# Attention with a running maximum: the shift's transpose in the scores' banks, later stack loads, diagonal masks by TensorE

## The diff under test

Three things change. The transpose of the shift (the negated maximum) takes a place in the rotation of the three banks of the pieces, and no longer one in the two slots of the halves; the semaphores of the pieces count it as one more use. The stacks of units 1, 2 and 3 are loaded in the attention block, no longer at the end of the first block. The masks of the diagonal are added in PSUM by up to four matmuls of 33 columns for each tile, with a constant mask and the identity; VectorE takes a plain maximum, and the strip, its memset and its load are gone.

```diff
-                    for u in range(STACKS):
-                        load_stack(sp, part_k, part_q, u, qst, kst, stack_in[u])
+                    load_stack(sp, part_k, part_q, 0, qst, kst, stack_in[0])
...
+    SHIFT_AT = 3
+    before_shift = [pieces_by(u + 1, SHIFT_AT - 1) if u + 1 < UNITS else pieces_by(u, EXTRA) for u in range(UNITS)]
+    def shift_use(u):
+        return before_shift[u] + u
+    def piece_use(n):
+        return n + sum(first <= n for first in before_shift)
...
+                load_stack(sp, part_k, part_q, 1, qst, kst, stack_in[1])
+                load_stack(sp, part_k, part_q, 2, qst, kst, stack_in[2])
                 shift(0)
+                load_stack(sp, part_k, part_q, 3, qst, kst, stack_in[3])
...
+                        for g in range(4):
+                            first = 128 * t + 32 * g - j0
+                            c0, c1 = max(first, 0), min(first + 33, 512)
+                            if c0 < c1:
+                                rows = slice(32 * g, 32 * g + 32)
+                                ins = pe.matmul(o[rows, c0:c1], m_main[:, rows], eye[:, c0 - first:c1 - first],
+                                                start=False, stop=True, skip_group_check=True)
...
                 def turn_shift(u):
-                    e = shift_use(u)
+                    m = shift_use(u)
                     pe.wait_ge(shift_done, u + 1)
-                    take_slot(e)
-                    pe.transpose(slot(e)[0:2 * TILES, 0:64].bitcast(BF16),
-                                 nhl[:, u, :, :].rearrange("p k y -> p (k y)"), eye) \
-                        .then_inc(slot_ready[e % SLOTS], 1)
+                    if m >= 3:
+                        pe.wait_ge(piece_taken, m - 2)
+                    pe.transpose(piece(m)[0:2 * TILES, 0:64].bitcast(BF16),
+                                 nhl[:, u, :, :].rearrange("p k y -> p (k y)"), eye).then_inc(piece_ready, 1)
...
-                    if half in (t // 8, (t + 1) // 8):
-                        at = STRIP_DIAGONAL - (128 * t - 1024 * half)
-                        dve.tensor_tensor_reduce(out=masked_scores[:, e % SLOTS, :], in0=slot(e),
-                                                 in1=strip[:, at:at + 1024], scale=1.0, scalar=-3.0e38,
-                                                 op0=ALU.add, op1=ALU.max, accum_out=dst) \
-                            .then_inc(slot_taken[e % SLOTS], 1)
-                    else:
-                        dve.tensor_reduce(dst, slot(e), AX.X, ALU.max).then_inc(slot_taken[e % SLOTS], 1)
+                    dve.tensor_reduce(dst, slot(e), AX.X, ALU.max).then_inc(slot_taken[e % SLOTS], 1)
```

More of the change, by code:

```diff
@@ L41 @@
 SLOTS = 2
-STRIP_DIAGONAL = T * 128 // 2 - 128
 GROUP = 4
@@ L69, in constants @@
     low = p % 32
-    masks = np.stack([np.eye(128), np.where((c <= low + 1) & (c < 32), NEG, 0)], 1).astype(bf)
-    at, row = np.meshgrid(np.arange(129), np.arange(128))
-    diagonal = np.where(((at > row) & (at < 32 * (row // 32) + 32)) | (at == row + 1), NEG, 0).astype(np.float32)
+    masks = np.stack([np.eye(128), np.where((c <= low + 1) & (c < 32), NEG, 0),
+                      np.where((c > low) & (c < 33), NEG, 0)], 1).astype(bf)
     no_next = np.zeros((128, T), np.float32)
     no_next[127, T - 1] = NEG
-    return {"turn": turn, "key_stack": key_stack, "masks": masks, "diagonal": diagonal, "no_next": no_next,
+    return {"turn": turn, "key_stack": key_stack, "masks": masks, "no_next": no_next,
             "eye": np.eye(128, dtype=np.float32)}
@@ L165, in program @@
         banks = ctx.enter_context(nc.psum_tensor("banks", [128, 8, 512], F32))
-        masks = sb("masks_sb", [128, 2, 128], BF16)
+        masks = sb("masks_sb", [128, 3, 128], BF16)
         eye32 = sb("eye32", [128, 128], F32)
@@ L188, in program @@
         urow = sb("urow", [128, C], F32, until_finish)
-        strip = sb("strip", [128, 2048], F32, until_finish)
         in_w = sem("in_w")
@@ L207, in program @@
         xb_in = sem("xb_in")
-        strip_clear = sem("strip_clear")
         fixed_in = sem("fixed_in")
@@ L285, in _ @@
                         if c == 1:
-                            pe.wait_ge(in_rest, 144)
+                            pe.wait_ge(in_rest, 128)
                         if c >= 1:
@@ L298, in _ @@
                     act.dma_start(w2[:, C:2 * C], a["L0_attn_Wv"]).then_inc(in_rest, 16)
-                    act.wait_ge(strip_clear, 1)
-                    act.dma_start(strip[:, STRIP_DIAGONAL:STRIP_DIAGONAL + 129], a["diagonal"]).then_inc(in_rest, 16)
                     act.dma_start(masks[:], a["masks"]).then_inc(in_rest, 16)
@@ L360, in _ @@
                 def _(pool):
-                    pool.memset(strip[:], 0.0).then_inc(strip_clear, 1)
                     for c in range(4):
@@ L374, in program @@
         attention(nc, ctx, a, out, banks, masks, eye32, nat, mx, nshift, xb, part_k, part_q, xb_in, borow, wguT, wdT,
-                  o_raw, zprod, qst, kst, stack_in, urow, strip, no_next, in_rest, fixed_in, until_finish)
+                  o_raw, zprod, qst, kst, stack_in, urow, no_next, in_rest, fixed_in, until_finish)
 def attention(nc, ctx, a, out, banks, masks, eye32, nat, mx, nshift, xb, part_k, part_q, xb_in, borow, wguT, wdT,
-              o_raw, zprod, qst, kst, stack_in, urow, strip, no_next, in_rest, fixed_in, until_finish):
-    eye, m_extra = masks[:, 0, :], masks[:, 1, :]
+              o_raw, zprod, qst, kst, stack_in, urow, no_next, in_rest, fixed_in, until_finish):
+    eye, m_extra, m_main = masks[:, 0, :], masks[:, 1, :], masks[:, 2, :]
     def sb(name, shape, dt, scope=ctx):
@@ L403, in attention @@
     shift_kept = sem("shift_kept")
-    score_ready = sem("score_ready")
-    exp_done = sem("exp_done")
+    piece_ready = sem("piece_ready")
+    piece_taken = sem("piece_taken")
     masked = sem("masked")
@@ L423, in attention @@
     v_staged = sem("v_staged")
-    SHIFT_AT = 3
     EXTRA = 2 * TILES
-    def turn_start(u):
-        return 10 * u - (u > 0)
     def half_use(u, i):
-        return turn_start(u) + i + (u > 0 and i >= SHIFT_AT)
-    def shift_use(u):
-        return turn_start(u + 1) + (SHIFT_AT if u + 1 < UNITS else 0)
+        return (EXTRA + 1) * u + i
     FIRST_AT = 6
@@ L467, in attention @@
         et = sb("et", [128, ETS, QB], F32, att)
-        masked_scores = sb("masked_scores", [128, 2, 1024], BF16, att)
         neg = sb("neg", [128, UNITS, TILES], F32, att)
@@ L482, in shift @@
                     r = u % STACKS
-                    e = shift_use(u)
-                    sp.wait_ge(slot_taken[e % SLOTS], e // SLOTS + 1)
+                    sp.wait_ge(piece_taken, shift_use(u) + 1)
                     for v in range(2):
                         sp.dma_start(qst[SHIFT_ROW:SHIFT_ROW + 2, r, v, :], shT[:, u % 2, :]).then_inc(shift_in[r], 16)
+                load_stack(sp, part_k, part_q, 1, qst, kst, stack_in[1])
+                load_stack(sp, part_k, part_q, 2, qst, kst, stack_in[2])
                 shift(0)
+                load_stack(sp, part_k, part_q, 3, qst, kst, stack_in[3])
                 for u in range(UNITS):
@@ L492, in _ @@
                     if u + STACKS < UNITS:
-                        sp.wait_ge(score_ready, PIECES * (u + 1))
+                        sp.wait_ge(piece_ready, piece_use(PIECES * u + T) + 1)
                         load_stack(sp, part_k, part_q, u + STACKS, qst, kst, stack_in[u % STACKS])
@@ L561, in scores @@
                         pe.wait_ge(shift_in[r], 32 * (u // STACKS + 1))
-                    if n >= 3:
-                        pe.wait_ge(exp_done, n - 2)
-                    o = piece(n)
+                    m = piece_use(n)
+                    if m >= 3:
+                        pe.wait_ge(piece_taken, m - 2)
+                    o = piece(m)
                     if p < T:
@@ L581, in scores @@
                                                 skip_group_check=True)
-                    ins.then_inc(score_ready, 1)
+                    ins.then_inc(piece_ready, 1)
                 def values(n):
@@ L587, in values @@
                     g = n % ETS
-                    pe.wait_ge(exp_done, n + 1)
+                    pe.wait_ge(piece_taken, piece_use(n) + 1)
                     pe.wait_ge(masked, masked_by(n))
@@ L638, in exps @@
                 def exps(n):
-                    act.wait_ge(score_ready, n + 1)
+                    m = piece_use(n)
+                    act.wait_ge(piece_ready, m + 1)
                     if n >= ETS:
                         act.wait_ge(pv_done, n - ETS + 1)
-                    act.activation(et[:, n % ETS, :], piece(n), ACT.Exp, scale=SCALE).then_inc(exp_done, 1)
+                    act.activation(et[:, n % ETS, :], piece(m), ACT.Exp, scale=SCALE).then_inc(piece_taken, 1)
                 def copy_shift(u):
-                    e = shift_use(u)
-                    act.wait_ge(slot_ready[e % SLOTS], e // SLOTS + 1)
+                    m = shift_use(u)
```

(8 more changed lines are left out.)

## The program it belongs to

```python
term1 = einsum('bhqd,bhkd->bhqk', Q, K)
term2 = einsum('bhqd,kd->bhqk', Q, r)
term3 = einsum('hd,bhkd->bhk', u, K)[:, :, None, :]
term4 = einsum('hd,kd->hk', v, r)[None, :, None, :]
scores = (term1 + term3 + _rel_shift(term2 + term4)) / sqrt(dk)
attn = softmax(scores, axis=-1)          # 2048 x 2048 for each head
out = einsum('bhqk,bhkd->bqhd', attn, V)
x = layernorm(x + out @ Wo + bo)
x = layernorm(x + ffn(x))
```

## The kernel as it stood

| | |
|---|---|
| Median of 3 runs | 1055.91 us (1055.64 to 1057.45) |
| Time of the profiled execution | 1057.22 us |
| Span of the profiled execution | 1055.5 us |
| TensorE matmul busy, whole span | 860.3 us (82%) |
| VectorE busy, whole span | 813.7 us (77%) |
| ScalarE busy, whole span | 740.2 us (70%) |
| Between 400 and 600 us: TensorE / VectorE / ScalarE busy | 191.2 / 169.5 / 171.6 us |
| Granted TensorE clock between 400 and 600 us | 1.00 of full speed |

### One profiled run, no edit

One profiled execution on the slowest core, in us unless ns is written; L12 is line 12 of the kernel. 1 busy time (PEld: TensorE's weight loads), 2 busy tenths in 40 slices (PEclk: granted clock), 3 DMA queues, 4 the chain that ended last, 5 costly groups with the idle time before them and its releaser, 6 DMA issues. The chain is left out here.

```text
span 1055.5 us, 50106 instructions
## 1 busy us (share of the span) xinstructions
PE 860.3 (82%) x21425; PEld 604.8 (57%) x21425; DVE 813.7 (77%) x1225; ACT 740.2 (70%) x1374; POOL 288.1 (27%) x1002
## 2 busy tenths in 40 slices
PE   5726999999999999999999999999999985433352
PEld 2402666666666666666666667666666664222232
DVE  4328888888888888888888888888888853588884
ACT  4503888888888888888888888888888872323322
POOL 3224223322222322222222222223222241212121
PEclk9756999999999999999999999999999997666775
DMA  8630111221111211112211122111222100000000
GB/s 237 204 100 3 49 49 51 56 59 53 49 50 56 57 56 50 49 53 54 59 52 49 50 58 57 54 50 49 54 56 59 29 3 3 1 0 0 11 10 20
DMA packets 38969, 54.23 MB, mean 51 GB/s; under 512 B 8920, under 2 KB 30360, under 8 KB 38552
## 3 DMA queue, kind: packets, MB, share of 16 engines
q1 hardware_dynamic: 35840, 48.86, 16.8%
q10 hardware_dynamic: 2912, 2.19, 0.8%
HBM read 44.98 MB, written 5.77 MB: 48 GB/s over the span
## 5 line engine op out<-in xcount | busy, mean ns | idle before, releaser
L642 ACT ACTIVATE et<-banks 128x512 f32<-128x512 f32 x1088 | 645.5, 599 | 117.6 <-PE banks L571 71.6
L571 PE MATMUL banks<-qst,kst 98*32 98x512 bf16 (+3 forms) x4864 | 408.2, 348 | 0.0
L696 DVE CUSTOM_DVE_ANT_0 masked_scores<-banks,strip 128x1024 bf16<-128x1024 f32 x272 | 333.2, 1225 | 90.5 <-PE banks L525 74.0
L597 PE MATMUL banks<-et,vst 128*32 128x128 f32 x8704 | 340.3, 273 | 8.0 <-ACT o_raw L655 5.2
L701 DVE TENSOR_REDUCE mx<-banks 128x1 f32<-128x1024 f32 x240 | 294.0, 1225 | 52.8 <-PE banks L525 26.1
L597 PEld LDWEIGHTS banks<-et,vst 128*32 128x32 f32 x8704 | 246.6, 110 | 77.4 <-ACT et L642 15.4
L519 PE MATMUL banks<-kst,qst 96*32 96x512 bf16 (+13 forms) x2560 | 188.0, 342 | 38.6 <-PEq L226 20.1
L525 PE MATMUL banks<-kst,qst 96*32 96x512 bf16 (+11 forms) x2496 | 188.8, 349 | 20.2 <-DVE mx L696 13.7
L571 PEld LDWEIGHTS banks<-qst,kst 98*32 98x32 bf16 x4864 | 146.7, 97 | 37.7 <-ACT et L642 2.0
L519 PEld LDWEIGHTS banks<-kst,qst 96*32 96x32 bf16 x2560 | 66.2, 97 | 90.2 <-issue 42.8
L525 PEld LDWEIGHTS banks<-kst,qst 96*32 96x32 bf16 x2496 | 67.9, 97 | 68.0 <-DVE mx L696 24.0
(11 more groups left out here) (141 smaller groups left out, 737.8 us busy)
## 6 DMA issues: line engine op xcount, KB each, us to landing
kst<-parts_k SPq DMA_DIRECT2D x128, 96.0 KB
kst<-parts_k SPq DMA_DIRECT2D x128, 64.0 KB
qst<-parts_q SPq DMA_DIRECT2D x128, 48.0 KB
kst<-parts_k SPq DMA_DIRECT2D x128, 32.0 KB
qst<-parts_q SPq DMA_DIRECT2D x128, 32.0 KB
parts_q<-prt SPq DMA_DIRECT2D x21, 128.0 KB, 5.1
turn_sb<-turn SPq DMA_DIRECT2D x8, 256.0 KB, 8.4
qst<-parts_q SPq DMA_DIRECT2D x128, 16.0 KB
```

The source lines that it names most:

```text
L571: ins = pe.matmul(o[32 * g:32 * g + 32, cols], kst[0:STACK_ROWS, r, v, j], qst[0:STACK_ROWS, r, v, cols], start=(cols.start == 0), stop=(c ...
L597: ins = pe.matmul(pv_bank[32 * x:32 * x + 32, out_cols], vst[:, u % 3, jb, :], et[:, g, 128 * x:128 * x + 128], start=(p == 0), stop=(p == T),
L642: act.activation(et[:, n % ETS, :], piece(n), ACT.Exp, scale=SCALE).then_inc(exp_done, 1)
L696: dve.tensor_tensor_reduce(out=masked_scores[:, e % SLOTS, :], in0=slot(e), in1=strip[:, at:at + 1024], scale=1.0, scalar=-3.0e38, op0=ALU ...
```

## On the chip

Faster: a run takes 3.8% less time than it did.

| | before | after |
|---|---|---|
| Median, us | 1056.01 (4 runs, 1055.64 to 1057.45) | 1016.45 (4 runs, 1012.59 to 1018.37) |
| Ratio to before | | 0.9618, 95% interval 0.9585 to 0.9651 |
| Profiled execution: time / span, us | 1057.22 / 1055.5 | 1012.59 / 1010.9 |
| TensorE matmuls in the profile | 21,425 | 22,497 |
| 400 to 600 us: TensorE / VectorE / ScalarE busy, us | 191.2 / 169.5 / 171.6 | 196.8 / 173.4 / 176.5 |

The kernel became 39.6 us faster; 1016 was forecast. The profiled execution before is the slowest of its four and the one after the fastest, so the spans differ by more (44.6 us) than the medians.

A forecast was written before the change was run, and what follows sets the result against it. The prediction took TensorE to set the pace in the steady attention. From 1055.9 us it took 40 for the stall, added 3 for the transpose and 13 for the masks, and took 15.5 for the start: 1016 us, range 1003 to 1033.

The forecast's parts named there:

- TensorE sets the pace in the unit loop, and VectorE's saved reads are worth nothing: Steady attention: TensorE is busy 191 of 200 us; VectorE's saved 0.08 us accumulator read is not on the path.
- The transpose in a score slot costs 0.64 us per unit, 40 us in all; in the pieces' banks it costs some 0.05 us, 3 us in all: Shift in each unit: moving its transpose to the banks ScalarE empties removes about 40 us of stall, leaving 3 us.
- A mask group holds TensorE for about 0.05 us, 13 us for 256 groups: Diagonal masks, four tiles a unit: each group of four small matmuls holds TensorE about 0.05 us, adding 13 us.
- The start is 15.5 us earlier: Attention start: first stack's issue ends at 53.69, an estimated 3 us to land, so maxima start near 56.7, not 72.23.
- The strongest way to a slower kernel, 0.24 us of hold for each mask group: Masks on TensorE: groups hold it their whole shown 0.24 us, adding 61 us, not 13: about 1064 us; slower 0.03.

## Afterwards

### Why the prediction was right, and which term was right by luck

The forecast of 1016 us (1003 to 1033) met the measured 1016.45 us. The main cause of the gain is that a small transpose no longer takes a buffer that the busiest engine needs: with everything but the masks of the change, the kernel took 1003.0 us, 53 us less than before. In its profile the 63 periods from one unit's negated maximum to the next take 724.3 us and not 760.1, 35.9 us less; an undisturbed one, which recurs to within 0.02 us, fell from 11.88 to 11.28 us. The first negated maximum comes 16.7 us earlier, because one operand stack and no longer four is issued ahead of it. The masks on TensorE then gave back 13.4 us.

- *TensorE sets the pace in the unit loop, and VectorE's saved reads are worth nothing.* Right. With the transpose back in the slots of the maxima, and the plain maxima kept, the kernel took 1046.88 us, 30.4 us more, and the unit rose to 11.98 us; with the masks back on VectorE the kernel took 1003.0 us and not 1016.45.
- *The transpose in a score slot costs 0.64 us per unit, 40 us in all; in the pieces' banks it costs some 0.05 us, 3 us in all.* Right. The step across the shift fell from 1.95 to 1.40 us, of which 0.03 us is a mask group; the undisturbed unit is 0.60 us longer with the transpose in the slots than in the banks, 38 us over 63 units where the two terms gave 37. Of these, 30.4 us showed in the time; the stall left almost none of the pauses told of below.
- *A mask group holds TensorE for about 0.05 us, 13 us for 256 groups.* The sum was right by luck: the masks cost 13.4 us, but not by that step. The 0.05 us was read from another group, of four matmuls of 128 columns; behind a group of 33 columns the next matmul starts after 0.03 us, and the undisturbed unit is 0.10 us longer with the four groups: some 6 to 7 us. The other 6 us or so are pauses of TensorE that I did not foresee. Adding two matmuls of one column behind each mask matmul took 1049.3 us, and repeating the whole mask twice more 1051.1 us: at 1 to 33 columns the price goes with the number of matmuls and not with their columns. It is about 33 us for 512 more groups, 0.06 us each, a little under half of it as a longer undisturbed unit and the rest in units that pauses lengthen.
- *The start is 15.5 us earlier.* Right. With the four stack loads put back into the first block alone the kernel took 1031.06 us, 14.6 us more. Its parts were off both ways: the first stack landed 5.1 us after its last issue (53.18 to 58.27) where I took 3 without a row for it, so TensorE started 14.0 us earlier; up to the first negated maximum 3.7 us more came in, 2.7 of them because an addition on VectorE (3.28 us before, 0.61 after, and 3.27 again with the four loads put back) no longer ran beside one on GpSimd.
- *The strongest way to a slower kernel, 0.24 us of hold for each mask group.* It did not come. Of the 0.19 to 0.24 us that a group shows, the 0.03 to 0.05 us up to the start of the next matmul are what counts. The Trainium skill, in "TensorE: Matmul & The Clock Gate", section "Back-to-back issue gap", gives matmuls of 1 to 64 columns a floor of about 25 ns. The trace agrees that columns do not matter at this size: 11.61 us a unit with one-column matmuls, 11.62 us with 33 columns. But a whole group of four took 0.03 us here, about one such floor and not four.

The pauses go with the arrival of instructions. They follow one another some 250 instructions apart, and 85 of the 86 in the two kernels with more mask matmuls end 1.2 to 1.6 us after a packet of 16,384 bytes in the queue that moves instructions. What stays open is why some blocks bring a pause and others none: in the kernel with one-column matmuls 36 of 156 packets did. The Trainium skill, in "Runtime: NRT & Kernel Launch", section "Instruction fetch mechanics", states that instructions are refilled in blocks of 256 and that a crossing is mostly hidden. The distance here agrees with the block (250 by the trace, 268 by the packets); where TensorE has no slack, pauses of 0.2 to 0.8 us are not hidden.

### What to carry to other kernels

A rare, small use of a buffer ring stalls the engine that fills the ring if the ring has only two places and a slow consumer; put it into a ring whose consumer has slack (here that ring also has a third place, and no run separates the two), and price the stall by the step between two starts, not by the idle time alone (1.95 against 1.31 us, with 0.41 us shown idle). Work that moves to the pacing engine is paid there however little it streams: taking 0.08 us reads off an engine with slack cost 13 us on TensorE. Issue only the first buffer's loads ahead of a barrier that all engines wait at (14.6 us here).

### What the runs showed of the hardware that was not expected

- Tiny matmuls are paid by number. 4,288 more TensorE instructions, in matmuls of one column with their weight loads, cost 33 us (1049.3 - 1016.45), 8 ns each. Of these, 14 us are in the undisturbed unit (63 times 0.23 us), and most of the rest in pauses, mostly of 0.2 to 0.8 us, that recur some 4.2 us, or 250 instructions, apart and end 1.2 to 1.6 us after a packet of instructions.
- A short VectorE addition of 128 x 256 took 3.28 us beside a GpSimd addition of 4.50 us and 0.61 us without one. The timeline before:

```profile
84.54 4.50 POOL L798 TENSOR_TENSOR xb<-xb,borow 128x2048 f32<-128x2048 f32 x1
86.23 3.28 DVE L722 TENSOR_TENSOR mx<-mx,no_next_sb 128x256 f32<-128x256 f32 x1
```

  and the timeline after:

```profile
66.15 4.53 POOL L794 TENSOR_TENSOR xb<-xb,borow 128x2048 f32<-128x2048 f32 x1
...
71.27 0.61 DVE L718 TENSOR_TENSOR mx<-mx,no_next_sb 128x256 f32<-128x256 f32 x1
```

  The VectorE instruction ended near GpSimd's end in the first case (89.51 and 89.04 us), as if it had waited for it. The Trainium skill, in "GPSIMD Engine Reference", section "Specifications", states that GpSimd shares its SBUF interfaces with VectorE, with contention for VectorE instructions that have two SBUF inputs; this one has two, and the trace agrees.
